# First layer's first key/value group in halves of 256 tokens, with one root for two norms and a second matmul product in place of an exchange by DMA

## Chip, cores and metric

One Trainium2 chip, one program on 8 cores, no communication between them. Cores 0 to 3 hold the first batch entry, cores 4 to 7 the second; within an entry all four cores repeat most of the work and each delivers every fourth token. The metric is the device time of the slowest core in microseconds (us).

## What is computed

The input `u` is (2, 1024, 128). A bidirectional state-space scan block comes first, then four transformer layers of width 128 with rotary grouped-query attention (16 query heads, 4 key/value groups, head width 64) and 8 experts. Cut to the joint that matters here:

```python
x = _layernorm(u + scan_block(u))              # per token: (x - mean) / sqrt(var + 1e-5)
for l in range(4):
    h = x * rsqrt(mean(x * x) + 1e-5) * ln1_w[l]
    q, k, v = h @ wq[l], h @ wk[l], h @ wv[l]
    q = q * cos + rot_half(q) * sin            # rot_half: [-second half, first half] of each head
    k = k * cos + rot_half(k) * sin
    x = clip(x + softmax(q @ k.T / 8 + causal) @ v @ wo[l]);  x = clip(x + experts(x))
return _layernorm(x + ffn(x))
```

## The kernel before, in words

The scan block ends with four output products (`s_so`), by pairs of 128-token tiles from the middle outward (`tiles_done(p)` is the tiles 3-p and 4+p). VectorE adds each pair to `x` (L1346) and takes its mean and variance (`moments`: L1332, L1333, L1334), GpSimd raises the variance to -1/2 (`root`, L813), VectorE normalises the tiles in place (`normalise`, L1337).

The layers follow as a list of slots, written out by hand, that all five instruction streams walk in the same order. A slot holds one main unit (the scores of one head for one tile of 128 queries, or half an expert) and at most one side event. `FIRST[0]` is the slot of the first unit of layer 0, here called slot 0; tables such as `POSITIONS_FIRST` place the side events relative to it, negative ones ahead of it. The side events are `norm` (root mean square of 512 tokens: squares L1385, root L813, scaling L1398), `tr` (four transposes L1800, then ScalarE writes `hT` L1004 and its rounded part `h_hi` L1006, and VectorE the remainder `h_lo` L1418), `qk` (one product of 128 rows by 512 tokens, for K or a pair of query heads), `v` (values of two tiles, L1817), and `x1` (selection of the core's own tokens for the end). Every side event passes through the same PSUM bank (`side_bank`).

Products that must be exact are split: `split_product` multiplies high by high, high by low and low by high (L1786 to L1788), with `qk_high` and `qk_low` splitting the weights of one group. A `qk` event is finished by the rotation, whose `rot_half` exchanges blocks of 32 partitions:

```python
for n in range(P // ROT):                # 4 DMAs on SyncE's queue, L736
    sp.dma_start(rb[to, i % 2, 0:w], q_sb[fr, i % 2, 0:w]).then_inc(s_swap[i % 2], 16)
```

The steps of one item are: product on TensorE, copy to `q_sb` by ScalarE (L1028), 4 DMAs to `rb`, cosine (L651), sine (L655) and addition (L1441) by VectorE, the high part by ScalarE (`high`, L1035) and the low part by VectorE (`low`, L1449 for K, L1456 twice for queries). The three numbers beside a `qk` entry are the slots, counted from the product, of cosine, high part (the sine and the addition one slot earlier) and low part.

`scores` (L1877, L1878) waits for the low parts of its K and its queries; then VectorE masks the scores and takes their maximum (`maximum`, L1469), ScalarE takes the exponential (L1070), TensorE transposes (L1894) and multiplies by the values (L1917). The first units use tile 1 of the queries and 256 keys, and the next four tile 3 and 512 keys.

## Time and profile before

| | us |
|---|---|
| median of 3 runs (lowest to highest) | 1362.31 (1361.35 to 1367.13) |
| the profiled execution, its own time | 1367.49 |
| its span on the slowest core (core 6) | 1365.8 |
| TensorE busy on core 6 | 1244.5 (91% of the span) |
| VectorE busy | 955.5 (70%) |
| ScalarE busy | 984.2 (72%) |
| GpSimd busy | 123.8 (9%) |

All views below are of core 6 unless a core is named. Times in them count from the first instruction of the core. "PEclk" is the granted clock of TensorE as a share of full speed (1.00 is 2.4 GHz, 0.50 is 1.2 GHz; a value between them is a mix over the stretch). A row of the timeline gives start, duration, engine, line and operation, and in brackets how long its engine had been idle and who released it.

### The profile page before, as it was taken

The numbers are of one execution on the slowest core, as the hardware profiler recorded it, in microseconds if no ns is written. First come the engines' busy times: TensorE is split into PE (matmuls) and PEld (weight loads), VectorE is DVE, ScalarE is ACT, GpSimd is POOL, SyncE is SP. The second block draws the span as 40 slices with busy tenths as digits, with TensorE's granted clock in tenths as the row PEclk, the third lists the DMA queues.
The fourth block names the chain that finished last, engine by engine and source line by source line (L and its number), as shares of the span: only waits on it lengthen the run. The fifth ranks groups of instructions, "written<-read, shape, count | busy, mean of one in ns | idle before, by whom it ended". The sixth has DMA issues, their size and how long they took to land.

```text
span 1365.8 us, 25404 instructions; the slowest of 8 cores (1354.2 to 1365.8 us)
## 1 busy us (share of the span) xinstructions
PE 1244.5 (91%) x8163; PEld 988.4 (72%) x8163; DVE 955.5 (70%) x2345; ACT 984.2 (72%) x2453; POOL 123.8 (9%) x136
## 2 busy tenths in 40 slices
PE   8895999999999988989999999899999999988987
PEld 4763777777778866677777788667777778876766
...
GB/s 128 2 1 90 46 56 45 31 20 30 13 18 43 64 99 43 48 46 18 19 29 10 29 55 88 64 56 45 27 20 24 24 13 44 49 75 39 44 12 28
DMA packets 36225, 55.85 MB, mean 41 GB/s; under 512 B 7808, under 2 KB 17024, under 8 KB 35584
## 3 DMA queue, kind: packets, MB, share of 16 engines
...
## 4 chain that ended last, share of the span: by engine, by line
PE 58%; DVE 17%; issue 15%; ACT 7%; DMA 1%; SPq 1%; POOL 1%; ACTq 0%; DVEq 0%; POOLq 0%
PE ps_o L1917 13%; PE ps_t L1894 10%; PE ps_s L1877 7%; PE ps_s L1878 5%; PE ps_t L1952 4%; PE ps_s L1786 3%; ACT arena L1070 3%; PE ps_s L1788 3%; PE ps_s L1787 3%; DVE ps_s L1469 3%; PE ps_o L1844 2%; DVE qs L1456 2%; DVE arena L1189 2%; DVE arena L655 1%; DVE arena L1441 1%
## 5 line engine op out<-in xcount | busy, mean ns | idle before, releaser
L1469 DVE CUSTOM_DVE_ANT_0 ps_s<-ps_s,masks 128x1024 f32<-128x1024 f32 (+7 forms) x416 | 320.6, 783 | 93.0 <-PE ps_s L1878 91.9
L1047 ACT ACTIVATE arena<-ps_t 128x512 f32<-128x512 f32 (+3 forms) x624 | 294.4, 516 | 108.0 <-PE ps_t L1894 107.2
L1070 ACT ACTIVATE arena<-ps_s,negmax 128x1024 f32<-128x1024 f32 (+7 forms) x416 | 321.8, 774 | 39.0 <-DVE negmax L1469 36.2
L1894 PE MATMUL ps_t<-ident,arena 128*128 128x128 f32 x1920 | 284.4, 277 | 8.0 <-ACT arena L1047 3.6
L1877 PE MATMUL ps_s<-k_hi,qs 128*128 128x512 f32 (+2 forms) x624 | 243.8, 394 | 24.8 <-ACT arena L1070 20.4
L1894 PEld LDWEIGHTS ps_t<-ident,arena 128*128 128x128 f32 x1920 | 223.8, 142 | 52.2 <-issue 30.0
L1917 PE MATMUL ps_o<-arena 128*64 128x256 f32 x1920 | 232.1, 387 | 5.5 <-issue 5.2
L1878 PE MATMUL ps_s<-k_lo,qs 128*128 128x512 f32 (+2 forms) x624 | 215.0, 354 | 0.0
L1917 PEld LDWEIGHTS ps_o<-arena 128*64 128x64 f32 x1920 | 132.3, 137 | 77.9 <-issue 23.0
L1877 PEld LDWEIGHTS ps_s<-k_hi,qs 128*128 128x128 f32 x624 | 119.9, 192 | 71.0 <-issue 49.9
L1506 DVE TENSOR_TENSOR arena<-arena,ps_s 128x512 f32<-128x512 f32 (+1 forms) x112 | 72.4, 647 | 97.1 <-ACT arena L1084 92.9
L1878 PEld LDWEIGHTS ps_s<-k_lo,qs 128*128 128x128 f32 x624 | 120.2, 193 | 12.5
L864 POOL TENSOR_TENSOR x<-x,arena 128x512 f32<-128x512 f32 x48 | 62.8, 1308 | 644.6 <-ACT arena L1098 644.6
L1084 ACT ACTIVATE arena<-ps_s 128x512 f32<-128x512 f32 (+1 forms) x112 | 63.3, 570 | 61.8 <-PE ps_s L1788 61.5
L1786 PE MATMUL ps_s<-h_hi,wg_hi 128*128 128x512 f32 (+1 forms) x224 | 92.1, 411 | 16.0 <-DVE wg_lo L1580 9.0
L1952 PEld LDWEIGHTS ps_t<-arena 128*128 128x128 f32 x832 | 101.1, 192 | 5.1 <-DVE arena L1506 1.2
L1952 PE MATMUL ps_t<-arena 128*128 128x128 f32 x832 | 102.6, 276 | 0.2
L1493 DVE TENSOR_TENSOR arena<-ps_o,r_out 128x256 f32<-128x256 f32 x104 | 44.0, 423 | 75.2 <-PE ps_o L1917 58.4
L1098 ACT ACTIVATE arena<-ps_t,comb 128x128 f32<-128x128 f32 x208 | 59.7, 368 | 48.1 <-PE ps_t L1952 48.1
L1070 ACT ACTIVATION_READ_ACCUMULATOR arena<-ps_s,negmax 128x1 f32 x416 | 93.1, 224 | 0.0
L1788 PE MATMUL ps_s<-h_hi,wg_lo 128*128 128x512 f32 (+1 forms) x224 | 86.4, 386 | 0.0
L1787 PE MATMUL ps_s<-h_lo,wg_hi 128*128 128x512 f32 (+1 forms) x224 | 86.3, 385 | 0.0
...
## 6 DMA issues: line engine op xcount, KB each, us to landing
...
```

The lines of the kernel that those rows point to most:

```text
L1047: act.activation(prob_t[:, quad, p, hh, k0:k1, :], ps_t[:, ch % 2, 0:(k1 - k0) * P].rearrange("p (k n) -> p k n", n=P), ACT.Copy).then_inc ...
L1070: act.activation(prob[:, n % R_PROB, 0:w], scores_of(n, 0, w), ACT.Exp, scale=-1.0, bias=negmax[:, n % R_ROW:n % R_ROW + 1], accum_out=row ...
L1469: dve.tensor_tensor_reduce(out=scores_of(n, 0, w), in0=scores_of(n, 0, w), in1=mask, scale=1.0, scalar=3e38, op0=ALU.add, op1=ALU.min, acc ...
L1506: dve.tensor_tensor(a_t[:, yi % 2, fh, 0:n], sg[:, m % 2, 0:n], bank(m % 2 * 2 + 1)[:, 0:n], ALU.mult)\
L1786: pe.matmul(dst, w_hi, hi, start=True, stop=False)
L1787: pe.matmul(dst, w_hi, lo, start=False, stop=False)
L1788: return pe.matmul(dst, w_lo, hi, start=False, stop=True)
L1877: pe.matmul(dst, q, k_hi[:, g, k0 * P:k0 * P + w], start=True, stop=False)
L1878: ins = pe.matmul(dst, q, k_lo[:, g, k0 * P:k0 * P + w], start=False, stop=True)
L1894: ins = pe.transpose(ps_t[:, ch % 2, k % CT * P:(k % CT + 1) * P], prob[:, n % R_PROB, k * P:(k + 1) * P], ident[:, :])
L1917: ins = pe.matmul(head_rows(j)[hh * HD:(hh + 1) * HD], v_all[:, kt, g * HD:(g + 1) * HD], prob_t[:, j % 2, :, hh, kt, :], start=(kt == 0), ...
L1952: ins = pe.matmul(bank(4 + yi % 2)[:, t * P:(t + 1) * P], a_t[:, yi % 2, fh, t * P:(t + 1) * P], wd[:, e, fh * P:(fh + 1) * P], start=(fh ...
```

## The change

Everything up to the first units of layer 0 is rearranged; the items that are handled apart are called pieces.

1. **One root for two norms.** For the first four tiles VectorE computes `both_var` = var (1 + eps) + eps², whose power -1/2 is the layer norm followed by the root mean square norm. GpSimd takes it for one tile at a time (`root_both`, ahead of `root`), VectorE writes the normalised tile straight to `hn` (L1503), TensorE transposes it. The in-place normalisation of `x` (eight tiles) goes to GpSimd. The event `norm` 0 of the first half of the tokens is gone.
2. **Halves.** `h_hi`, `h_lo` and the three items of group 0 (K, queries 1, queries 2) are made for 256 tokens at a time: `PIECES` are (K, Q1, Q2) of tokens 0 to 255, then of 256 to 511. The first units need the first three only.
3. **A second product.** The weights' columns are exchanged within each head (`exchange`, ScalarE, during the scan, into `wg_hi` and `wg_lo`, which are idle until the experts), and each piece is two split products in two banks, so the rotation reads both from PSUM and no DMA and no copy is needed.
4. **Moved.** `qk_split` 0 goes into the scan; `v` 1, `x1` 1 and the items of groups 1 and 2 go behind slot 0:

```diff
-    ("qk_split", 0): -57, ("norm", 0, 0): -30, ("x1", 1): -26, ("tr", 0, 0): -20,
-    ("qk", 0, 0, 0): (-13, 2, 5, 6), ("qk_split", 1): -13, ("qk", 0, 2, 0): (-10, 1, 2, 6),
-    ("qk", 0, 1, 0): (-9, 3, 4, 5), ("v", 1): -8, ("qk", 1, 1, 0): (-1, 3, 5, 6), ("qk_split", 2): 0,
-    ("qk", 1, 0, 0): (2, 1, 5, 6), ("v", 0): 3, ("qk", 1, 2, 0): (5, 2, 3, 6), ("x1", 0): 6,
-    ("qk", 2, 0, 0): (7, 1, 7, 9), ("qk", 2, 1, 0): (15, 1, 7, 8), ("qk", 2, 2, 0): (18, 3, 6, 9),
+    ('qk_split', 1): -2,
+    ('v', 0): 3,
+    ('v', 1): 5,
+    ('qk', 1, 1, 0): (7, 3, 4, 5),
+    ('qk_split', 2): 6,
+    ('qk', 1, 0, 0): (8, 1, 4, 5),
+    ('norm', 0, 1): 8,
+    ('x1', 0): 9,
+    ('qk', 1, 2, 0): (11, 2, 4, 5),
+    ('tr', 0, 1): 12,
+    ('x1', 1): 14,
+    ('qk', 2, 0, 0): (13, 1, 4, 5),
...
+OPENING = [(-5, -6, -6, -3), (-5, -4, -4, -2), (-4, -4, -3, -2), (-3, -3, -1, 0), (-1, 1, 1, 2), (-1, 1, 2, 2)]
+PIECE_BANKS = [(0, 1), (2, 3), (4, 5), (7, 6), (4, 5), (7, 6)]
...
+            def root_both(p):
+                t = CT - 1 - p
+                pool.wait_ge(s_var, NT // 2 + p + 1)
+                pool.tensor_tensor(both_rstd[:, t:t + 1], both_var[:, t:t + 1], neg_half[:, t:t + 1], ALU.pow)\
+                    .then_inc(s_pow1, 1)
...
+            for p in range(NT // 2):
+                pool.wait_ge(s_oh1, p + 1)
+                pool.wait_ge(s_pow, NT // 2 + p + 1)
+                for t in range(NT)[tiles_done(p)]:
+                    ins = pool.tensor_scalar(x[:, t, :], x[:, t, :], mean_var[:, t, 0:1], rstd[:, t:t + 1],
+                                             ALU.subtract, ALU.mult)
+                ins.then_inc(s_x, 1)
...
+                if v == 8:
+                    qk_high(0)
+                if v == 9:
+                    act.wait_ge(s_qhi, 1)
+                    exchange(0, s_swhi)
+                if v == 10:
+                    act.wait_ge(s_qlo, 1)
+                    exchange(1, s_swlo)
...
+            def piece_rotate(i):
+                what, cols = PIECES[i][0], piece_cols(i)
+                plain, other = (bank(b)[:, 0:HW] for b in PIECE_BANKS[i])
+                dve.wait_ge(s_op, 2 * i + 1)
+                dve.tensor_tensor(piece_ra[what][:, cols], plain, cos_t[:, cols], ALU.mult).then_inc(s_vs, 1)
+                dve.wait_ge(s_op, 2 * i + 2)
+                dve.tensor_tensor(piece_rb[what][:, cols], other, sin_t[:, cols], ALU.mult).then_inc(s_vs, 1)
+                vs[0] += 2
+                dve.wait_ge(s_vs, vs[0])
+                dve.tensor_tensor(piece_ra[what][:, cols], piece_ra[what][:, cols], piece_rb[what][:, cols], ALU.add)\
+                    .then_inc(s_orot, 1)
...
+            def piece_products(i):
+                what, half = PIECES[i]
+                cols, col = piece_cols(i), piece_col(i)
...
+                if half:
+                    pe.wait_ge(*((s_hh, 1), (s_orot, 3), (s_orot, 4))[what])
+                pe.wait_ge(s_ohl, 2 if what == 0 and half else half + 1)
+                for b, (w_hi, w_lo) in zip(PIECE_BANKS[i], ((wqk_hi, wqk_lo), (wg_hi, wg_lo))):
+                    split_product(bank(b)[:, 0:HW], w_hi[:, 0, col:col + P], w_lo[:, 0, col:col + P],
+                                  h_hi[:, cols], h_lo[:, cols]).then_inc(s_op, 1)
```

The four numbers of a piece in `OPENING` are the slots of its products, rotation, high part and low part.

On VectorE, ahead of the first unit of layer 0, this stands in the kernel before, from the fourth pair's variance to the first item's cosine (`L1571` and `L1573` are `qk_low`, `ISA hn,ssq` the squares):

```order
147 L1334 TENSOR_SCALAR var<-mean_var 128x2 [waits s_vs]
148 L1337 TENSOR_SCALAR x<-x,mean_var,rstd 128x128 [waits s_pow]
...
156 L1571 TENSOR_TENSOR wqk_lo<-wqkv,wqk_hi 128x256 [waits s_qhi,s_const,s_x]
...
158 L1385 ISA hn,ssq<-x 128x128
...
166 L1391 TENSOR_SCALAR var<-ssq 128x4 [waits s_sq]
167 L1398 TENSOR_TENSOR hn<-x,rstd 128x512 [waits s_pow]
168 L1418 TENSOR_TENSOR h_lo<-hT,h_hi 128x512 [waits s_sf]
...
171 L651 TENSOR_TENSOR arena<-arena,cos_t 128x512 [waits s_sf] x2
```

In the changed kernel the same place reads:

```order
153 L1483 TENSOR_SCALAR var<-mean_var 128x2
154 L1503 TENSOR_SCALAR hn<-x,mean_var,both_rstd 128x128 [waits s_pow1] x4
155 L1509 SCALAR_TENSOR_TENSOR h_lo<-ps_o,wlay,h_hi 128x256 [waits s_ohh0]
156 L1509 SCALAR_TENSOR_TENSOR h_lo<-ps_o,wlay,h_hi 128x256 [waits s_ohh1]
157 L1522 TENSOR_TENSOR arena<-ps_s,cos_t 128x256 [waits s_ohl,s_op,s_const]
158 L1524 TENSOR_TENSOR arena<-ps_s,sin_t 128x256 [waits s_op]
159 L1527 TENSOR_TENSOR arena<-arena 128x256 [waits s_vs]
```

Twenty-three instructions between variance and first rotation have become six, and the first rotation reads the product's banks.

On TensorE, around the first scores (`L2087`, `L2088`), the changed kernel has the products of pieces 4 and 5 directly ahead of the first four units, and the values of tiles 0 and 1 (`L2023`) ahead of the first unit with 512 keys:

```order
174 L1970 MATMUL ps_t<-h_hi,wqk_hi 128x256 [waits s_ohl,s_orot]
...
180 L1970 MATMUL ps_o<-h_hi,wqk_hi 128x256 [waits s_ohl,s_orot]
...
185 L1972 MATMUL ps_o<-h_hi,wg_lo 128x256
186 L2087 MATMUL ps_s<-k_hi,qs 128x256 [waits s_olo]
...
193 L2088 MATMUL ps_s<-k_lo,qs 128x256
194 L2106 MATMUL ps_t<-ident,arena 128x128 [waits s_orot,s_e]
...
196 L2023 MATMUL ps_o<-wlay,hT 128x256 [waits s_hh,s_orot]
...
198 L2087 MATMUL ps_s<-k_hi,qs 128x512 [waits s_e,s_olo]
```

Before, the item of group 1 stood directly ahead of the first scores, and those waited for the low parts of all of group 0:

```order
164 L1786 MATMUL ps_o<-h_hi,wqk_hi 128x512 [waits s_hl,s_qlo,s_sf]
165 L1787 MATMUL ps_o<-h_lo,wqk_hi 128x512
166 L1788 MATMUL ps_o<-h_hi,wqk_lo 128x512
167 L1877 MATMUL ps_s<-k_hi,qs 128x256 [waits s_lo]
...
174 L1878 MATMUL ps_s<-k_lo,qs 128x256
```

What moved: group 0 was 9 matmuls of 512 columns and is now 36 of 256, twice the columns; the first units stand behind all six pieces and ahead of every item of group 1.

## Rows read from the trace of the kernel before

**Rows 1.** Stages of core 6, busy time of each engine, clock, DMA

```profile
core 6: us, PE busy (x) PEld busy (x) DVE busy (x) ACT busy (x) POOL busy (x), PEclk, DMA share, GB/s
102.00:119.70 17.70, 9.72 (x52) 8.80 (x50) 11.89 (x48) 5.00 (x14) 3.83 (x5) 0.63 0.32 115
119.70:136.20 16.50, 8.63 (x16) 4.46 (x16) 9.96 (x16) 6.63 (x12) 0.00 (x0) 0.50 0.25 61
136.20:142.30 6.10, 5.79 (x21) 4.70 (x22) 4.63 (x15) 3.51 (x11) 0.00 (x0) 0.62 0.37 95
142.30:163.20 20.90, 18.50 (x111) 14.90 (x110) 18.55 (x58) 17.75 (x47) 1.38 (x1) 0.81 0.14 33
163.20:200.00 36.80, 35.62 (x222) 27.14 (x221) 31.46 (x95) 30.20 (x98) 0.00 (x0) 0.82 0.23 60
```

**Rows 2.** Span and mean granted clock of two cores

```profile
core 0: 1358.3 us, clock 0.974
...
core 6: 1365.8 us, clock 0.957
```

**Rows 3.** Timeline of core 6 from the last variance to the first product

```profile
110.54 0.17 DVE L1334 TENSOR_SCALAR var<-mean_var 128x2 f32<-128x2 f32 x1
...
110.79 0.72 POOL L813 TENSOR_TENSOR rstd<-var,neg_half 128x2 f32<-128x2 f32 x1 [0.92 <-DVE var L1334]
...
114.55 1.01 POOL L813 TENSOR_TENSOR rstd<-var,neg_half 128x4 f32<-128x4 f32 x1 [3.03 <-DVE var L1391]
...
116.43 1.09 PE L1800 MATMUL ps_o<-ident,hn 128*128 128x128 f32 x4 [1.54 <-DVE hn L1398]
...
118.85 0.69 DVE L1418 TENSOR_TENSOR h_lo<-hT,h_hi 128x512 fp32r<-128x512 f32 x1 [2.57 <-ACT h_hi L1006]
...
119.69 0.77 PE L1786 MATMUL ps_o<-h_hi,wqk_hi 128*128 128x512 f32 x1 [2.17 <-DVE h_lo L1418]
```

**Rows 4.** Timeline from the first product to the first scores

```profile
121.34 0.60 ACT L1028 ACTIVATE arena<-ps_o 128x512 f32<-128x512 f32 x1 [2.03 <-PE ps_o L1788]
121.97 15.74 SPq L736 DMA_DIRECT2D arena<-arena  x16
...
127.44 0.60 ACT L1028 ACTIVATE arena<-ps_o 128x512 f32<-128x512 f32 x1 [3.16 <-DVE arena L1441]
...
128.09 2.08 PE L1817 MATMUL ps_o<-wlay,hT 128*128 128x256 f32 x4 [2.11 <-ACT arena L1028]
...
131.87 0.69 DVE L655 TENSOR_TENSOR arena<-arena,sin_t 128x512 f32<-128x512 f32 x1 [0.59 <-DMA arena<-arena]
...
133.38 2.81 DVE L1456 TENSOR_TENSOR qs<-arena,qs 64x512 fp32r<-64x512 f32 x4
...
136.25 0.58 PE L1877 MATMUL ps_s<-k_hi,qs 128*128 128x256 f32 x1 [2.74 <-DVE qs L1456]
```

**Rows 5.** Timeline: nearest rows for operations of 256 columns

```profile
94.58 0.73 POOL L848 TENSOR_TENSOR arena<-arena 128x256 f32<-128x256 f32 x1 [1.90 <-DVE arena L1278]
...
100.63 1.54 ACT L987 ACTIVATE arena<-ps_s,arena 128x256 f32<-128x256 f32 x4
...
136.84 0.41 PE L1877 MATMUL ps_s<-k_hi,qs 128*128 128x256 f32 x1
...
137.06 0.41 PE L1878 MATMUL ps_s<-k_lo,qs 128*128 128x256 f32 x1
```

**Rows 6.** Two lines of VectorE in the scan: duration min/median/max in ns

```profile
L1284 DVE TENSOR_TENSOR arena<-arena,hn x14: 416/424/1077, 63.0 to 99.4; 128x256 f32<-128x256 f32 x14
...
L1272 DVE TENSOR_TENSOR hn<-ps_o,arena x14: 410/417/418, 62.5 to 98.9; 128x256 f32<-128x256 f32 x14
```

**Rows 7.** Timeline of ScalarE at two units of the scan

```profile
78.81 1.14 ACT L969 ACTIVATE arena<-ps_s,arena 128x128 f32<-128x128 f32 x4 [1.26 <-PE ps_s L1724]
...
82.12 1.14 ACT L969 ACTIVATE arena<-ps_s,arena 128x128 f32<-128x128 f32 x4 [2.17 <-PE ps_s L1724]
```

**Rows 8.** Timeline behind slot 0: maxima of slots 4 and 16, a norm, a split

```profile
142.28 0.69 DVE L1469 CUSTOM_DVE_ANT_0 ps_s<-ps_s,masks 128x512 f32<-128x512 f32 x1
...
147.80 1.38 POOL L813 TENSOR_TENSOR rstd<-var,neg_half 128x4 f32<-128x4 f32 x1 [32.25 <-DVE var L1391]
...
163.16 0.70 DVE L1469 CUSTOM_DVE_ANT_0 ps_s<-ps_s,masks 128x512 f32<-128x512 f32 x1 [0.56 <-PE ps_s L1878]
...
169.66 0.42 DVE L1571 TENSOR_TENSOR wqk_lo<-wqkv,wqk_hi 128x256 fp32r<-128x256 f32 x1 [1.65 <-ACT wqk_hi L1117]
170.00 0.28 DVE L1573 SCALAR_TENSOR_TENSOR wqk_lo<-wqkv,wqk_hi 128x128 fp32r<-128x128 f32 x1
```

More of the change, by code:

```diff
@@ L112 @@
 POSITIONS_FIRST = {
[5 rows of a table removed]
-    ("qk_split", 3): 19, ("qk_split", 4): 20,
-}
+    ('qk_split', 0): -57,
+    ('qk', 2, 1, 0): (15, 1, 7, 8),
+    ('qk', 2, 2, 0): (18, 3, 6, 9),
+    ('qk_split', 3): 19,
+    ('qk_split', 4): 20,
+    ('qk_split', 1): -2,
[10 more added lines that the diff above has]
+    ('qk', 2, 0, 0): (13, 1, 4, 5),
+}
+HW = CW // 2
+PIECES = [(what, half) for half in range(2) for what in range(3)]
+OPENING = [(-5, -6, -6, -3), (-5, -4, -4, -2), (-4, -4, -3, -2), (-3, -3, -1, 0), (-1, 1, 1, 2), (-1, 1, 2, 2)]
+PIECE_BANKS = [(0, 1), (2, 3), (4, 5), (7, 6), (4, 5), (7, 6)]
+IN_OPENING = [("norm", 0, 0), ("tr", 0, 0)] + [("qk", 0, what, 0) for what in range(3)]
 def make_schedule():
@@ L281, in own_cols, with pieces_at, splits_of @@
     return slice(halves[0] * P, (halves[-1] + 1) * P)
+def pieces_at(k, stage):
+    return [i for i in range(len(PIECES)) if FIRST[0] + OPENING[i][stage] == k]
+def splits_of(l, w, c):
+    return NORM.get((l, w, c), -1) + 2
 def item_width(what):
@@ L961, in tile_squares, with qk_high, exchange @@
                 ins.then_inc(s_ssq, 1)
+            def qk_high(i):
+                act.wait_ge(s_wqkv[i % 2], 16 * (i // 2 + 1))
+                done = [ev for ev in ITEMS if qkv_of(ev) == i - 2]
+                if done:
+                    act.wait_ge(s_side, SIDE[done[-1]] + 1)
+                elif i == 2:
+                    act.wait_ge(s_op, 2 * len(PIECES))
+                act.activation(wqk_hi[:, i % 2, 0:QW], wqkv[:, i % 2, 0:QW], ACT.Copy)
+                act.activation(wqk_hi[:, i % 2, QW:], wqkv[:, i % 2, QW:], ACT.Copy, scale=-HD ** -0.5).then_inc(s_qhi, 1)
+            def exchange(part, signal):
+                for a in range(2):
+                    ins = act.activation(swapped[part][:, :, a, :], straight[part][:, :, 1 - a, :].bitcast(F32), ACT.Copy)
+                ins.then_inc(signal, 1)
             for v in range(NV):
@@ L1331, in moments @@
                 for t in range(NT)[tiles]:
-                    step(dve.bn_stats(bn[:, t % 2, :], src[:, t, :]))
-                    step(dve.bn_aggr(mean_var[:, t, :], bn[:, t % 2, :]))
+                    ins = dve.bn_stats(bn[:, t % 2, :], src[:, t, :])
+                step(ins)
+                for t in range(NT)[tiles]:
+                    ins = dve.bn_aggr(mean_var[:, t, :], bn[:, t % 2, :])
+                step(ins)
+                if src is x:
+                    t = tiles.start
+                    dve.tensor_scalar(both_var[:, t:t + 1], mean_var[:, t, 1:2], 1.0 + EPS, EPS * EPS, ALU.mult, ALU.add)
                 dve.tensor_scalar(var[:, tiles], mean_var[:, tiles, 1], EPS, None, ALU.add).then_inc(s_var, 1)
@@ new lines, in open_low @@
+            def open_low(half):
+                cols = slice(half * HW, (half + 1) * HW)
+                dve.wait_ge(s_ohh[half], 1)
+                dve.scalar_tensor_tensor(out=h_lo[:, cols], in0=bank(7 - half)[:, 0:HW], scalar=wlay[:, 0, 0:1],
+                                         in1=h_hi[:, cols].bitcast(F32), op0=ALU.mult, op1=ALU.subtract)\
+                    .then_inc(s_ohl, 1)
+            open_low(0)
+            open_low(1)
+            dve.wait_ge(s_ohl, 2)
+            dve.sem_inc(s_hl, 1)
```

147 lines of the change are left out of this document (119 added, 28 removed).

## The prediction

> **What bounds the kernel now.** I read the cores' spans first: core 6 is the slowest, 7.5 us behind core 0, at a mean clock of 0.957 against 0.974 [rows 2]. So the sum is made on core 6. Then the busy times by stage. From 102 to 136.2 us, between the scan and the first scores, no engine is busy more than two thirds of the time, and TensorE's clock is granted at 0.50: a chain of single steps [rows 1]. From 142.3 us, where the units have 512 keys, TensorE is busy 18.5, VectorE 18.6 and ScalarE 17.8 of 20.9 us. The time of the opening comes off the end one for one as long as the work behind it keeps its pace, and that stage has little room for work pushed into it.
>
> The timeline gives the opening's two parts. From the last variance to the first product it takes 110.71 to 119.69 us: normalise, squares, a second root, scaling, transposes, three writes [rows 3]. From the first product to the first scores it takes 119.69 to 136.25 us: three items one behind another through a copy, 4 DMAs and their landing, the second item's exchange alone 127.44 to 131.87, and four low parts of 0.70 us at the end [rows 4].
>
> **The change, step by step.**
>
> *From variance to first product.* Fewer waits between the statistics save about 0.4 us (the gaps they close lie between 0 and 0.2 us for each of the last pairs), so the last variance stands at 110.3. The root of one column is not in the trace; two columns take 0.72 and four 1.01 us [rows 3], so it lies between 0 and 0.72, and by the line through both rows it is nearest 0.57. With about 0.2 us from semaphore to start that is 111.1. Then one tile of 128 columns is scaled, an estimated 0.3 from 0.42 for 256: 111.4. Four transposes take 1.09 [rows 3]; two of them, one already done, 0.5: 111.9. ScalarE's write of 128x256 from PSUM takes 0.39 (1.54 for 4) [rows 5]: 112.35. VectorE's low part, 0.42 like other 128x256 operations with a PSUM input [rows 6]: 112.8. Before it was 119.69. **Gain 6.9.** The weights, split and exchanged in the scan, are long ready.
>
> *From first product to first scores.* At the half clock, matmuls of 256 columns start 0.21 to 0.22 us apart [rows 5], so a split product takes 0.64 and a piece 1.28. Before, three matmuls of 512 (twice 0.21 or 0.43 each) were followed by ScalarE 1.65 us after the first began [rows 3, 4], which leaves 0.36 for latency; piece 0's two banks are ready at 113.8 and 114.45. A rotation is three VectorE operations of 0.42, the next of which can start 0.34 after the last when it needs no result (169.66 to 170.00) [rows 8]: 1.1 us. A low part of K is 0.35, of a query pair 0.7 (half of the 0.70 each of [rows 4], twice). VectorE in its order: rotations 0, 1, 2 end at 115.25, 116.35 and 117.4, low part 0 at 117.75, rotation 3 at 118.8, low parts 1 and 2 at 120.2. TensorE: pieces 0 to 3 until 117.9, piece 4 (which needs rotation 2, done) until 119.2, piece 5 until 120.5. Only then the first scores, which stand behind them in the queue; their low part 1 is done at 119.5. So TensorE's 36 matmuls, double the columns, set this end. Before it was 136.25. **Gain 15.7 in all**, 8.8 of it here.
>
> *Slots 0 to 3.* Rotations 4 and 5 and three low parts (4.0 us of VectorE) stand among the first four maxima. Rotation 5 ends at about 124.7; only then may the values of tiles 0 and 1 use the side bank, and their matmuls, 2.08 us at this clock [rows 4], stand ahead of the first scores with 512 keys. These start at about 126.8, and the maximum of slot 4 at 127.8 instead of 142.28 [rows 8]. Gain 14.5: **1.2 lost**.
>
> *Slots 4 to 16.* VectorE was busy 18.55 of 20.9 us here [rows 1]. Of the items' work it had 8.3 us (by count of operations of 0.61 to 0.70) and gets 8.1: group 1 comes in, but the low part of its second query pair and the rotation of group 2's K move out behind slot 16. The split of weights 2 comes in, 0.6. The norm of the second half had a sine and an addition behind its squares, which covered part of GpSimd's 1.38 us root [rows 8]; now only a short reciprocal stands there: 1.0 more idle. ScalarE takes three more copies (about 1.9 us), hidden in its 3.1 us of idle. **1.4 lost**, from −0.2 + 0.6 + 1.0. Costs of nothing here: the item `x1` 1 and `v` 1 on TensorE (about 3 us), covered by VectorE's pace; without that cover they cost 3.
>
> *Behind slot 16.* The 2.6 us of VectorE's work pushed out lands in a stretch where VectorE is busy 31.5 of 36.8 us [rows 1] and waits 1.65 us for ScalarE at one place [rows 8]. Bounds 0 and 2.6, I take **1.3 lost**.
>
> *In the scan.* ScalarE's six new operations (some 0.7 us in each of three units) lie in idle of 1.26 to 2.17 us [rows 7]; without it they would cost 2.1. VectorE's two new ones, 0.6 us, stand directly ahead of a product it was about to make: 0 to 0.6, **0.3 lost**.
>
> *The normalising of x on GpSimd.* Its 128x256 operation takes 0.73 us [rows 5], so eight of 128x128 from 112 on end before 118, and the first reader comes near 131. But there may be a toll on VectorE. The same addition in the scan, L1284, takes 416 to 424 ns mostly and 1077 at worst, while L1272, one input of which is in PSUM, never exceeds 418 [rows 6]. The Trainium skill, page "SBUF — State Buffer", section "Who interferes with whom", says that a VectorE instruction with two SBUF inputs and a GpSimd instruction that reads SBUF exclude each other for a whole instruction. The trace agrees with it at 1077 against 418. By that rule the additions of rotations 0 and 1 could each be held, 0.6 us each by the row, and the sum below would be 1.2 smaller; by the median row it is as it stands. I keep the median, as the matmuls, not VectorE, end the stretch last, and leave 1.2 to the range.
>
> *Sum:* 15.7 − 1.2 − 1.4 − 1.3 − 0.3 = 11.5, and I take 11.0 for the queue time of the exchanges under their shorter lags (below). The profiled execution took 1367.5 by itself, 1.7 over its span, and 5.2 more than the median, so I take differences only: 1356.5 in its place, and **1351.3** against the median of 1362.3.
>
> **The rivals.**
>
> *The whole opening is kept.* Speaking for it: waits of 0.56 and 1.65 us in the stage behind [rows 8] show that VectorE isn't its only bound, and TensorE may have its full clock sooner, as it works steadily from 112.8 on. Then 15.7 less at most 0.7: 1347.3.
>
> *The exchanges come out of hiding.* The four DMAs of an item take SyncE some 2.5 us to issue and land about 2 us later: 4.43 us from copy to sine, 16 issues in 15.74 us [rows 4]. The items of group 1 and the K of group 2 now stand at slots 7, 8, 11 and 13 with the sine three slots behind each, at 1.7 us a slot (20.9 for 12). If all four hold VectorE for 1.5 us, 6 more are lost: 11.5 − 6 = 5.5, or 1356.8. Against it: the first two only lack about 0.5 us by this count, and that half microsecond is in my sum.
>
> *Slower: TensorE stays at half clock.* The clock was 0.50 through the whole opening and rose only in the stage after the first scores, 0.62 on average in 136.2 to 142.3 and 0.81 behind it, where TensorE was busy 5.8 of 6.1 us and then 18.5 of 20.9 [rows 1]. In the changed kernel, slots 0 to 3 wait for VectorE's pieces, and TensorE does about 4 of 6 us. If that kept the clock at 0.50, each us of matmul behind it would grow by 0.81/0.50 − 1 = 0.62. The 54 us of TensorE up to 200 us [rows 1] would grow by 33 and the kernel would end near 1362.3 − 11 + 33 = 1384. It decides once some 30 us of matmul run at half clock (18 us lost against the 11 gained, for over 0.5% slower). The Trainium skill, page "TensorE: Matmul & The Clock Gate", section "What's actually happening", says that the throttled state is the default and activity releases it, and the rows agree: 0.50 while TensorE was busy 8.6 of 16.5 us, 0.81 while it was busy 18.5 of 20.9. Against it: the units from slot 4 on are as dense as before, and 0.81 came with them.
>
> *The change doesn't bring the pieces forward.* The halves only help if the first scores wait for the first half. By my count they wait for all six products. If VectorE were faster or TensorE slower than I take, the end would move only with TensorE: each 10% of piece time is 0.8 us. This is a size, not another case.
>
> **How the numbers follow.** A measurement of this kernel tells about 0.5% (6.8 us) from no change, so faster means below 1355.5. My sum with its bounds (13.5 to 7.5) holds 0.60: about 1348.8 to 1354.8. The whole opening kept: 0.20. The exchanges exposed: 0.14. Half clock: 0.04. The remaining 0.02 are disturbances either way. Faster: 0.60 + 0.20 + 0.04 of the exposed case = 0.84; same: 0.11; slower: 0.05. The range reaches to the kept opening and to the exposed exchanges: 1345.5 to 1357.
>
> **What the profile of the changed kernel would show.** First piece product near 112.8 us on core 6, first scores (L2087) near 120.5 behind the last product of piece 5 rather than behind a low part; no DMA between the experts' weights and slot 8; the maximum of slot 4 near 127.8, that of slot 16 near 150 (163.16 − 13.1), and from the second layer on the same distances as before, about 11 us earlier. GpSimd's eight operations on x should end before 118, and L1527 should be 0.42 us but for one or two. I am wrong if TensorE's clock is below 0.8 behind slot 8, if sines wait for DMA in slots 10 to 16 by more than 1 us each, or if the first scores stand at 123 or later, which would mean that VectorE's chain, not TensorE, ends the opening.

## The result and the profile after

The changed kernel takes **1353.24 us** (median of 8 runs, 1350.88 to 1358.80), the kernel before 1362.83 on the same chip; the ratio is **0.9934, 95% interval 0.9915 to 0.9954**. That is 9.0 us (6.3 to 11.6), where 11.0 was forecast, and 1353.24 lies inside the forecast range of 1345.5 to 1357.

The cores' spans of the profiled execution, against [rows 2]:

```profile
core 0: 1345.6 us, clock 0.984
...
core 3: 1349.2 us, clock 0.977
...
core 6: 1347.7 us, clock 0.983
```

Whatever the kernel, some cores are granted a clock of 0.81 for 100 us and more where others have 1.00: cores 4 to 7 in the execution of [rows 2] (from some 40 to 199 us), two cores in those of v_behind and late_splits, four in that of second_root. So every distance below counts from the end of the last variance ahead of the layers, as the median of the eight cores in one execution. The columns are the first product of group 0, the first scores, the start of the maximum of slots 0 to 32, and of slot 127, the last of the first layer; all in us, for every kernel of this study:

| | product | scores | 0 | 4 | 8 | 12 | 16 | 20 | 32 | 127 | ratio to before, interval |
|---|---|---|---|---|---|---|---|---|---|---|---|
| before | 9.0 | 25.5 | 26.4 | 31.6 | 41.7 | 47.2 | 52.4 | 59.5 | 77.0 | 293.2 | |
| after | 2.8 | 10.2 | 11.6 | 17.6 | 23.3 | 32.7 | 40.6 | 49.8 | 66.7 | 282.7 | 0.9934 (0.9915–0.9954) |
| one_root_alone | 4.2 | 21.5 | 22.3 | 27.5 | 37.4 | 43.0 | 50.1 | 56.9 | 73.8 | 289.7 | 0.9978 (0.9965–0.9991) |
| whole_width | 3.2 | 12.8 | 17.5 | 22.0 | 27.0 | 36.4 | 44.1 | 53.3 | 70.2 | 286.2 | 0.9965 (0.9947–0.9983) |
| x_on_vector | 3.8 | 11.3 | 12.7 | 18.9 | 24.1 | 34.9 | 42.9 | 52.1 | 69.1 | 285.0 | 0.9956 (0.9932–0.9981) |
| two_matmuls | 2.8 | 9.7 | 11.1 | 17.4 | 23.1 | 32.4 | 40.3 | 49.5 | 66.4 | 282.3 | one time only |
| scores_first | 2.8 | 9.1 | 10.5 | 17.8 | 23.1 | 33.5 | 42.3 | 51.5 | 68.4 | 284.3 | 0.9965 (0.9945–0.9986) |
| keep_warm | 2.8 | 10.3 | 11.7 | 17.6 | 22.9 | 33.4 | 42.6 | 51.8 | 68.7 | 284.6 | 0.9944 (0.9911–0.9977) |
| v_behind | 2.8 | 10.3 | 11.7 | 17.9 | 24.7 | 34.3 | 41.8 | 51.1 | 68.0 | 283.9 | 0.9957 (0.9919–0.9994) |
| late_splits | 2.8 | 10.2 | 11.1 | 17.8 | 23.4 | 33.0 | 40.5 | 48.1 | 66.7 | 282.2 | 0.9928 (0.9892–0.9965) |
| second_root | 2.8 | 10.4 | 11.8 | 17.9 | 23.6 | 33.8 | 42.3 | 51.5 | 68.7 | 285.0 | 0.9934 (0.9900–0.9967) |
| no_exchange | 2.8 | 10.3 | 11.7 | 17.7 | 23.3 | 32.6 | 40.6 | 49.8 | 66.8 | 282.7 | one time only |
| x1_later | 2.8 | 10.2 | 11.6 | 17.7 | 23.3 | 33.1 | 40.2 | 49.8 | 70.0 | 286.8 | 0.9970 (0.9958–0.9982) |
| three_relieved | 2.8 | 10.3 | 11.7 | 17.8 | 23.3 | 34.2 | 42.5 | 52.1 | 71.1 | 287.9 | 0.9977 (0.9968–0.9986) |

The cores of one row lie at most 0.9 us apart at the first scores and 1.2 to 4.2 at slot 127 (the changed kernel: 282.2 to 284.8), so differences of some tenths there say nothing. By the timed ratios, the intervals of one_root_alone, x1_later and three_relieved lie clear of the changed kernel's; those of the other variants overlap it.

The gain is made at the first scores (15.3 us), is 14.0 at slot 4, 9.7 at slot 20 and 10.5 at slot 127. It isn't kept whole behind the first layer: counted in the same way it is 9.7 at slot 255, the last of the second layer, 8.8 at slot 383, the last of the third, and 8.4 at the end of the program. Two stretches of core 6, from the variance to slot 4 and from there to slot 20, columns as in [rows 1]. Before:

```profile
110.71:142.28 31.57, 17.57 (x49) 11.69 (x50) 19.80 (x53) 12.18 (x28) 1.73 (x2) 0.54 0.36 111
142.28:170.20 27.92, 25.52 (x152) 19.63 (x150) 23.73 (x72) 23.48 (x66) 1.38 (x1) 0.81 0.14 34
```

After:

```profile
103.76:121.35 17.59, 11.81 (x57) 9.28 (x58) 15.04 (x45) 8.42 (x23) 7.48 (x10) 0.85 0.31 119
121.35:153.18 31.83, 26.91 (x170) 20.45 (x169) 27.09 (x79) 26.75 (x75) 1.02 (x1) 0.97 0.21 48
```

The third number, VectorE's, says where the gain comes from: its work over both stretches fell only from 43.5 to 42.1 us, its idle time from 16.0 to 7.3. The work that used to fill gaps of the opening (19.8 to 15.0) moved behind slot 4 (23.7 to 27.1), ScalarE's likewise (23.5 to 26.8), and there the stretch grew by 3.9 us and VectorE's idle time stayed about the same (4.2, then 4.7). The clock of core 6 in this stretch, 0.81 before and 0.97 after, isn't what makes it longer: in the kernel before, cores 0 to 3, with a clock of 0.92 to 1.00 in slots 4 to 16, took 27.1 to 28.0 us for slots 4 to 20, core 6 27.9.

The timeline of the opening in the changed kernel, core 6, answers to [rows 3, 4]:

```profile
103.67 1.27 DVE L1503 TENSOR_SCALAR hn<-x,mean_var,both_rstd 128x128 f32<-128x128 f32 x4
103.84 0.72 POOL L888 TENSOR_TENSOR both_rstd<-both_var,neg_half 128x1 f32<-128x1 f32 x1 [0.17 <-DVE var L1483]
...
105.42 0.48 ACT L1239 ACTIVATE h_hi<-ps_o,wlay 128x256 fp32r<-128x256 f32 x1 [0.20 <-PE ps_o L1977]
105.94 0.88 DVE L1509 SCALAR_TENSOR_TENSOR h_lo<-ps_o,wlay,h_hi 128x256 fp32r<-128x256 f32 x2 [0.99 <-ACT h_hi L1239]
106.56 0.55 PE L1970 MATMUL ps_s<-h_hi,wqk_hi 128*128 128x256 f32 x1 [1.24 <-DVE h_lo L1509]
107.65 0.42 DVE L1522 TENSOR_TENSOR arena<-ps_s,cos_t 128x256 f32<-128x256 f32 x1 [0.84 <-PE ps_s L1972]
...
111.65 0.39 PE L1970 MATMUL ps_t<-h_hi,wqk_hi 128*128 128x256 f32 x1 [0.76 <-DVE arena L1527]
...
113.09 1.74 DVE L1540 TENSOR_TENSOR qs<-arena,qs 64x256 fp32r<-64x256 f32 x4
113.99 0.38 PE L2087 MATMUL ps_s<-k_hi,qs 128*128 128x256 f32 x1
```

From 107.65 us to the first maximum at 115.40 VectorE has no pause over 0.2 us. TensorE does wait for it: the product at 111.65 for a rotation, 0.76 us, and the next one 0.47.

### The profile page after: what moved, and what is told of

Its sections match the earlier page's. It is cut to its first block, busy times and chain, and to the rows that moved or that the text cites. A ratio compares the mean times of both kernels' runs of the same rounds, so it can differ in the third digit from the quotient of the medians.

```text
span 1349.2 us, 25473 instructions; the slowest of 8 cores (1345.6 to 1349.2 us)
## 1 busy us (share of the span) xinstructions
PE 1232.4 (91%) x8190; PEld 980.8 (73%) x8190; DVE 951.2 (71%) x2350; ACT 986.0 (73%) x2461; POOL 131.1 (10%) x147
## 4 chain that ended last, share of the span: by engine, by line
PE 58%; DVE 16%; issue 15%; ACT 8%; DMA 1%; POOL 1%; SPq 0%; ACTq 0%; DVEq 0%; POOLq 0%
PE ps_o L2131 12%; PE ps_t L2106 10%; PE ps_s L2087 7%; PE ps_s L2088 6%; PE ps_t L2166 5%; PE ps_s L1970 3%; ACT arena L1182 3%; PE ps_s L1972 3%; PE ps_s L1971 3%; DVE ps_s L1658 2%; PE ps_o L2050 2%; DVE arena L1319 2%; DVE arena L704 1%; DVE qs L1645 1%; DVE arena L1630 1%
## 5 line engine op out<-in xcount | busy, mean ns | idle before, releaser
L2087 PE MATMUL ps_s<-k_hi,qs 128*128 128x512 f32 (+2 forms) x624 | 242.7, 392 | 20.9 <-ACT arena L1182 19.6
L2088 PE MATMUL ps_s<-k_lo,qs 128*128 128x512 f32 (+2 forms) x624 | 213.8, 352 | 0.0
L2131 PEld LDWEIGHTS ps_o<-arena 128*64 128x64 f32 x1920 | 131.3, 136 | 78.0 <-issue 23.7
L2087 PEld LDWEIGHTS ps_s<-k_hi,qs 128*128 128x128 f32 x624 | 118.5, 190 | 66.9 <-issue 48.3
L2088 PEld LDWEIGHTS ps_s<-k_lo,qs 128*128 128x128 f32 x624 | 118.8, 190 | 12.8
```

Of the source, the lines that this page charges most:

```text
L2087: pe.matmul(dst, q, k_hi[:, g, k0 * P:k0 * P + w], start=True, stop=False)
L2088: ins = pe.matmul(dst, q, k_lo[:, g, k0 * P:k0 * P + w], start=False, stop=True)
L2131: ins = pe.matmul(head_rows(j)[hh * HD:(hh + 1) * HD], v_all[:, kt, g * HD:(g + 1) * HD], prob_t[:, j % 2, :, hh, kt, :], start=(kt == 0), ...
```

## The experiments: what the parts are worth

**one_root_alone**, put on the kernel before:

```diff
-            ins = normalise(x, t)                       # VectorE, eight tiles, ahead of the norm
+            dve.tensor_scalar(hn[:, t, :], x[:, t, :], mean_var[:, t, 0:1], both_rstd[:, t:t + 1], ...)
+            # GpSimd: root_both, then the eight tiles of x; norm (0, 0) is gone; ("x1", 1): -26 -> 14
```

> The first part alone, put on the kernel before: one root gives the scale of the first norm (both_rstd), VectorE writes hn from it at once, GpSimd normalises x behind it; the first group is still made by whole items with the DMA exchange, in their old slots (only the x1 matmuls of slot -26 stand in slot 14, since they would hold the transposes until GpSimd is done). Theory: the opening is two stretches in series, so this one keeps its own share: first transposes-and-product 6 us earlier against the end of the last variance (9.0 to about 3), product to first scores still 16.5 us, so first scores about 19.5 us behind the variance, and about 6 us less at the end, ratio 0.9955. Rival: the second part does nearly all of it, since the exchange's DMA would have waited anyway, and this part alone brings under 3 us at the end (ratio over 0.998).

First scores 21.5 (4.0 earlier), slot 127 3.5 earlier, ratio 0.9978: between theory and rival, nearer the rival. It isn't 6 us, because without the halves the four transposes, two writes of 512 columns and one low part still stand in series (product at 4.2 in place of 2.8), and behind it the items took 0.8 us more: on core 0 the sines waited 3.3 us for the exchange's DMAs, before 2.6.

Then the moved `x1` 1 took some of it back: slot 12 is 4.3 us earlier than before, slot 16 only 2.3. On all eight cores VectorE waited 2.45 us for the scores of slot 16 (before 0 to 0.57), since TensorE's product ahead of them waited for the side bank until ScalarE had copied `x1` out (`x_own`). Core 6:

```profile
150.02 1.06 PE L1848 MATMUL ps_o<-x,select 128*128 128x128 f32 x8
...
152.73 0.50 PE L1824 MATMUL ps_o<-h_hi,wqk_hi 128*128 128x512 f32 x1 [1.54 <-ACT x_own L1039]
...
154.19 0.70 DVE L1507 CUSTOM_DVE_ANT_0 ps_s<-ps_s,masks 128x512 f32<-128x512 f32 x1 [2.45 <-PE ps_s L1916]
```

So the 3.5 us are what the first part brings together with this move, and of the gain at slot 127 (10.5) the second part adds 7.0. What the first part is worth without the move, no run shows; by what slot 16 lost against slot 12 it would be some 2 us more, an estimate.

**whole_width**, three pieces of 512 tokens:

```diff
-PIECES = [(what, half) for half in range(2) for what in range(3)]
+PIECES = [(what, half) for half in range(1) for what in range(3)]    # banks (0, 1), (2, 3), (4, 5)
```

> The changed kernel with three pieces of 512 tokens in place of six of 256 (k, then the two query pairs; all else as in it). If VectorE's operations set both the first scores and the slots behind them: first scores about 2 us later (12.2 us behind the variance, where the changed kernel has 10.2), but by slot 4 VectorE has done 9.7 us of rotations and low parts (14 of 0.69) in place of 11.8 (28 of 0.42), so slot 4 stands at the same 17.6 us within 0.5, and the end is equal within 1 us: the halves carry nothing. Rival, the count of my prediction: the halves are worth their earlier start, about 1 to 2 us at slot 4 and behind it, ratio about 0.995 in place of 0.9934.

The theory fell, and the rival's 1 to 2 us were too few. VectorE did do less (14 wide operations for 28 narrow), but slot 4 came 4.4 us later and slot 127 3.5. VectorE's timeline on core 6 shows it waiting at every change of hands:

```profile
108.66 0.69 DVE L1522 TENSOR_TENSOR arena<-ps_s,cos_t 128x512 f32<-128x512 f32 x1 [1.87 <-PE ps_s L1972]
109.86 0.69 DVE L1524 TENSOR_TENSOR arena<-ps_s,sin_t 128x512 f32<-128x512 f32 x1 [0.52 <-PE ps_s L1972]
...
115.17 1.39 DVE L1540 TENSOR_TENSOR qs<-arena,qs 64x512 fp32r<-64x512 f32 x2 [0.73 <-ACT qs L1253]
...
119.94 1.39 DVE L1540 TENSOR_TENSOR qs<-arena,qs 64x512 fp32r<-64x512 f32 x2 [0.80 <-ACT qs L1253]
```

Against this order halves are worth 3.5 us, by filling waits, not by saving work. Part of it is my order, in which the last piece stood ahead of the first maximum; how much, no run shows.

**x_on_vector**, the eight operations on `x` on VectorE behind `hn`:

```diff
-                    ins = pool.tensor_scalar(x[:, t, :], x[:, t, :], mean_var[:, t, 0:1], rstd[:, t:t + 1], ...)
+                    ins = normalise(x, t)               # VectorE, ahead of open_low
```

> The changed kernel with the eight operations that normalise x back on VectorE, directly behind the four that write hn. One-for-one theory: they cost 8 x 0.28 = 2.2 us ahead of the low part of h, first scores at 12.4 us behind the variance, and 2 us more at the end. Rival: the wait of VectorE of 1.45 us ahead of the maximum of slot 6, where TensorE sets the time, takes most of it up; slot 4 is 2 us later and slot 8 only 0.5 us. The other operations of VectorE in the opening keep their 0.42 us each, whichever engine normalises x; if a port shared with GpSimd had cost something, the additions of L1527 would be shorter by 0.05 us or more each.

2.1 us of operations moved the first scores by 1.1, because 0.99 of them fit into VectorE's wait for `h_hi`; slot 4 was 1.3 and slot 8 only 0.8 later, near what the rival said. But then slot 12 lost 2.2 and slot 127 2.3: on seven of eight cores a sine of slots 10 to 12 now waited 0.4 to 1.3 us for its DMA. So the end came out near the theory's 2 us, and not for its reason. The toll of the port is seen at the same time. VectorE's addition of two SBUF inputs with GpSimd at work (after), then without it (x_on_vector), and GpSimd's operation in one_root_alone; count: min/median/max in ns, on core 5, core 5 and core 6:

```profile
L1527 DVE TENSOR_TENSOR arena<-arena x6: 425/426/517, 109.7 to 119.4; 128x256 f32<-128x256 f32 x6
```
```profile
L1526 DVE TENSOR_TENSOR arena<-arena x6: 424/425/426, 110.2 to 120.0; 128x256 f32<-128x256 f32 x6
```
```profile
L873 POOL TENSOR_SCALAR x<-x,mean_var,rstd x8: 788/793/1244, 106.4 to 112.9; 128x128 f32<-128x128 f32 x8
```

One of the three additions that ran beside GpSimd took 0.09 us longer (on cores 2 and 3 two of them did, on core 7 one by 0.03), and three of GpSimd's eight operations in one_root_alone 0.20, 0.45 and 0.42, each beside an operation of VectorE with two inputs in SBUF; without GpSimd no addition took over 426 ns on any core. The rule of the Trainium skill, page "SBUF — State Buffer", section "Who interferes with whom", has the two contend for one read port. The runs agree in kind, and the toll on the opening was about 0.1 us, not the 1.2 that I kept for it in the range.

## The experiments: what sets the first scores

**two_matmuls**:

```diff
-                    split_product(bank(b)[:, 0:HW], w_hi..., w_lo..., h_hi[:, cols], h_lo[:, cols]).then_inc(s_op, 1)
+                    pe.matmul(..., w_hi, h_hi[:, cols], start=True, stop=False)       # no w_hi x h_lo
+                    pe.matmul(..., w_lo, h_hi[:, cols], start=False, stop=True).then_inc(s_op, 1)
```

> The changed kernel without one of the three matmuls of each product of the opening (the one with the low part of h), 24 in place of 36; the result lacks that term. If VectorE's chain of rotations and low parts sets the first scores, only the first rotation comes earlier, by one matmul for the plain and one for the exchanged product, and first product to first scores goes from 7.4 to about 7.0 us. If TensorE's matmuls set it, as my prediction said, it goes to about 5.7 us (8 of the 24 matmuls ahead of the first scores at 0.21 us fall away).

First product to first scores went from 7.4 to 6.9 us (6.7 to 7.4 on the cores), and not to 5.7. A third of TensorE's matmuls gone gave 0.5: VectorE's chain sets this end.

**scores_first**:

```diff
-OPENING = [..., (-3, -3, -1, 0), (-1, 1, 1, 2), (-1, 1, 2, 2)]
+OPENING = [..., (-3, 0, 1, 1), (0, 1, 1, 2), (0, 1, 2, 2)]
```

> The changed kernel with the opening's order changed: the rotation of the fourth piece (k, second half) stands behind the first maximum on VectorE, where it stood ahead of the low part of the first query piece, and the products of the last two pieces stand behind the scores of slots 0 and 1 on TensorE. Theory (VectorE's chain sets the first scores, VectorE's sum of work sets slot 4): first scores 1.2 us earlier (9.0 us behind the variance in place of 10.2), first maximum 1.2 us earlier, and slot 4, by which all the same work must be done, stays at 17.6 within 0.3; the end stays too. Rival, the reading by which an earlier first score is worth its time: slot 4 and the end come 1 us earlier as well.

First scores 9.1 and first maximum 10.5, each 1.1 earlier, slot 4 at 17.8: as the theory said, the first scores by themselves are worth nothing. What no theory had is that slots 12 and 16 came 0.8 and 1.7 later (below).

## The experiments: where 4 us were lost between slots 4 and 20

**keep_warm**. The clock fell to half once more, behind the pieces, on all eight cores. On core 0 TensorE had not a single matmul from 116 to 118 us; from 118 to 120 it was busy 1.25 us, still at 1.00, and then the clock fell:

```profile
116.00:118.00 2.00, 0.00 (x0) 0.00 (x0) 1.97 (x9) 0.56 (x2) 0.00 (x0) 1.00 0.34 97
...
120.00:122.00 2.00, 1.85 (x6) 1.26 (x5) 1.93 (x6) 1.18 (x5) 0.00 (x0) 0.63 0.00 0
122.00:124.00 2.00, 2.00 (x9) 1.65 (x8) 1.57 (x6) 1.93 (x7) 0.00 (x0) 0.52 0.00 0
```

```diff
+                        if k == FIRST[0] + 2:
+                            for _ in range(18):
+                                pe.matmul(scores_of(3, 0, 2 * P), qs[:, 0, 0, 0:P], k_hi[:, 0, 0:2 * P], start=True, stop=True)
                         scores(UNIT[u] + 1)
```

> The changed kernel with 18 more matmuls of 128x256 between the scores of slots 2 and 3, into the bank that the scores of slot 3 then overwrite; they fill the 2.2 us in which TensorE waits for the rotations of the last two pieces. Theory: it is that idle time after which the granted clock goes back to half at 120 us; with it filled, the clock stays at 1.0, scores(4), v(1) and scores(6) take about half as long, VectorE's wait of 1.2 to 1.45 us ahead of the maximum of slot 6 falls under 0.3 us, and all from slot 6 on comes 1.2 us earlier. Rival: the clock falls all the same, or the wait is for something else, and slot 6 stays at 20.9 us behind the variance.

The same two stretches with the gap filled:

```profile
120.00:122.00 2.00, 1.76 (x9) 1.17 (x8) 1.92 (x6) 1.18 (x5) 0.00 (x0) 1.00 0.00 0
122.00:124.00 2.00, 1.22 (x6) 1.07 (x7) 1.41 (x6) 2.00 (x8) 0.00 (x0) 1.00 0.00 0
```

The fall is gone on all eight cores, so the idle time had cost the clock. But slot 6 came only 0.5 us earlier: `v` 1 now waited 0.86 us for ScalarE's copy of `v` 0 out of the side bank. And all eight cores then had a sine wait 0.5 to 1.7 us for a DMA; slot 20 was 2.0 later than in the changed kernel.

**v_behind**:

```diff
-    ('v', 1): 5,
+    ('v', 1): 6,
```

> The changed kernel with the second product of values, v(1), in slot 6 in place of 5, so that TensorE makes scores(6) ahead of it. In the changed kernel v(1) took 1.13 to 1.21 us at the half clock between scores(4) and scores(6), for which VectorE waited 1.2 to 1.45 us. Theory: maximum of slot 6 comes 1.1 us earlier, and slots 8 to 20 the same. Rival: ScalarE, busy for 5.25 of 5.48 us there, copies v(1) out later and its exponentials with it, and VectorE gets its wait back by slot 8.

Slot 6 came at 19.8 against 20.9, the 1.1 us of the theory; slot 8 at 24.7 against 23.3. The rival was right: the next item's product waited 0.9 to 1.4 us for the side bank.

**second_root**:

```diff
+                    dve.sem_inc(s_var, 1)
+                    return                       # ahead of the 4 squares and var of norm (0, 1), which are left out
+                # GpSimd: rstd[4:8] = both_var ** -0.5 * rstd * var, ready for the scaling
```

> The changed kernel with the one root carried to the second group too: the four squares, the mean and the root that norm (0, 1) makes in slot 8 are left out, since GpSimd has worked out the same scale from both_var and the first root. It takes 1.04 us of VectorE's work (four squares 0.21 each, their sums, var) and the wait of 0.38 us for the root out of slots 8 to 9. If VectorE's work decides when slot 20 comes, as the sums of the traces say (42.1 of 49.4 us busy), slot 12 and all behind it come 1.0 to 1.4 us earlier, ratio about 0.9924. Rival: the time reappears as a wait for the exchange's DMA or for the weights of slot 20, and slot 20 gains under 0.4 us.

Some 1.3 us of VectorE's work and wait were taken out (0.9 and 0.38) and slot 12 came no earlier (33.8; 33.1 on the best core against 32.5). The waits came back for scores (0.87 for 0.36) and, on six cores, for the DMA (0.3 to 1.2). The ratio is that of the changed kernel. VectorE's sum of work is not what sets these slots.

**no_exchange**, second_root without these DMAs:

```diff
-                        sp.dma_start(rb[to, i % 2, 0:w], q_sb[fr, i % 2, 0:w]).then_inc(s_swap[i % 2], 16)
+                        sp.sem_inc(s_swap[i % 2], 16 * (P // ROT))       # up to slot 18; the sine reads q_sb
```

> The kernel second_root without the exchange's DMAs of the first layer's items up to slot 18: the product with the sine reads the copy of the product as it is, and SyncE issues nothing for them; these items' rotations are then not those of the reference. Theory: in second_root the 1.4 us taken from VectorE came back because two items' eight transfers, 0.63 us apart on SyncE's queue, land no sooner than their sines want them (waits of 0.3 to 1.2 us on six cores); without them slot 12 comes at 31.5 and slot 20 at 48.4 us behind the variance or earlier. Rival: TensorE's queue (scores behind items' products and transposes) sets these slots, the waits of VectorE for scores grow in place of the DMA's, and slot 20 stays over 50.

Slot 12 at 32.6 and slot 20 at 49.8, to 0.1 us the changed kernel's, with 0.9 us less work on VectorE and no DMA: the rival was right, if not in its "over 50". The chain of the changed kernel that ended last shows what is left, core 0, start and length:

```profile
129.20 0.43 PE ps_o L1970
...
130.13 0.61 ACT arena L1140
130.78 1.16 PE ps_o L2016 x8
131.94 0.18 PE ps_s L2087
...
133.61 0.67 ACT arena L1182 x2
...
139.22 0.59 ACT h_hi L1115
139.85 0.50 PE ps_o L1970
```

Product, copy, `x1`, scores, transposes, exponential, `h_hi`, next product: TensorE and ScalarE by turns, tied by the one side bank. From 144.6 us on VectorE stands in this chain too. Up to there VectorE and the DMA stand beside it with some tenths of a us to spare. The landing is seen on the one core of the changed kernel where the DMA had nothing to spare (core 4):

```profile
136.52 0.69 DVE L704 TENSOR_TENSOR arena<-arena,sin_t 128x512 f32<-128x512 f32 x1 [1.56 <-DMA arena<-arena]
```
```profile
L804 SPq DMA_DIRECT2D arena<-arena x10: 507/590/592, 128.6 to 137.5; - x10
...
DMA to landing us min/median/max: 1.9/2.0/3.5
```

Two items' eight transfers take 8 x 0.63 = 5.0 us to issue, and one that lands after 3.5 in place of 2.0 us holds the sine.

In slots 12 to 16 there is a second loss, on some cores of nearly every kernel: 7.0 to 7.9 us at a clock of 1.00, and mostly 8.3 to 9.5 (7.2 to 10.4 at the ends) where the stretch has 0.62 to 0.90. The same kernel, no_exchange, on core 0 and on core 2:

```profile
138.00:140.00 2.00, 0.91 (x7) 0.67 (x7) 1.92 (x8) 2.00 (x6) 0.00 (x0) 1.00 0.00 0
140.00:142.00 2.00, 1.68 (x11) 1.55 (x12) 1.67 (x7) 1.60 (x5) 0.00 (x0) 1.00 0.02 4
```
```profile
138.00:140.00 2.00, 0.58 (x4) 0.35 (x3) 1.93 (x8) 2.00 (x7) 0.00 (x0) 1.00 0.02 4
140.00:142.00 2.00, 2.00 (x10) 1.82 (x10) 1.29 (x5) 1.00 (x4) 0.00 (x0) 0.59 0.00 0
```

On core 2 TensorE had been busy 0.58 us in the two ahead, and its clock fell to half; on core 0 it kept 1.00. The four slots took 9.5 against 7.9 us. The busy time of those two us alone doesn't tell the two cases apart: core 0 of the changed kernel had 0.58 us as well and kept its clock:

```profile
138.00:140.00 2.00, 0.58 (x5) 0.34 (x4) 1.93 (x7) 2.00 (x6) 0.00 (x0) 1.00 0.36 82
140.00:142.00 2.00, 2.00 (x15) 1.87 (x16) 1.67 (x6) 1.47 (x5) 0.00 (x0) 1.00 0.22 49
```

The changed kernel has the fall on core 4 (0.80, 8.6 us), scores_first on six cores, keep_warm on six. That is where these two lost their slots 12 to 20. A sine's wait for its DMA stood ahead of it on four of the six cores and on all six; but no_exchange has the fall on three cores without any such wait. So that a wait here is paid again in clock is likely, not shown. The page "TensorE: Matmul & The Clock Gate" of the Trainium skill, section "What's actually happening", has activity release the throttle; both falls in the changed kernel agree: TensorE was busy 0.00 us from 116 to 118 ahead of the one on core 0, and 0.00 from 138 to 140 ahead of the one on core 4.

**late_splits**:

```diff
-                    qk_low(SLOTS[k]["qk_split"])           # VectorE, all layers
+                    qk_low(SLOTS[k - 1]["qk_split"])       # and ('qk_split', 1): -2 -> 2
```

> The changed kernel with the low part of each split of query and key weights one slot behind its high part on VectorE (all layers), and with the first split from slot -2 to 2. Theory: 0.63 us leave VectorE's queue ahead of the first maximum (first maximum 1.4 us behind the first scores becomes 0.8), and VectorE's waits of 0.45 and 1.09 us for the high parts, near slots 6 and 20, are gone: 1.5 us by slot 20, and of the 2.8 us of such waits in the whole program most, so 2 to 2.5 us at the end. Rival: work put off is not work saved; the first maximum comes 0.6 us earlier, slot 6 does not, and the product that needs the low part waits on TensorE in place of VectorE.

First maximum 0.5 earlier, slot 20 1.7 earlier at 48.1, slot 32 at 66.7 as ever: taken back by a wait of 1.85 us for an exponential just behind slot 20. At slot 127 0.5 us are left (282.2), where the theory had 2 to 2.5. The ratio, 0.9928, can't be told from 0.9934.

**x1_later**:

```diff
-    ('x1', 0): 9,      ('x1', 1): 14,
+    ('x1', 0): 22,     ('x1', 1): 84,
```

> The changed kernel with the two groups of x1 matmuls (eight each, 1.16 us of TensorE's queue, and a copy of 0.27 us on ScalarE) moved from slots 9 and 14, where the change had put them, to slots 22 and 84. Since taking VectorE's work (second_root) and the exchange's DMA (no_exchange) away left slot 20 at 49.8 us, the chain through slots 8 to 13 should be TensorE's queue (9.3 of 9.5 us busy between slots 8 and 12) and ScalarE's behind it. Theory: with 1.16 us less in slot 9 and in slot 14, slot 12 comes 0.3 to 1.0 us earlier (the second item's sine stands 0.1 us behind the landing of its exchange, so not all of it) and slot 20 1 to 1.7 us earlier. Rival: three chains lie within 0.5 us of each other and relieving one alone gives nothing, as with the other two: slot 20 stays within 0.4 us of 49.8, or loses by waits for the DMA.

Slots 12 and 20 hardly moved (33.1, 49.8), as the rival said. On cores 4 to 7 a sine now waited 1.2 to 2.0 us for its DMA. On cores 0 to 3, whose sines waited 0.3 us at most, slot 16 came 0.5 to 1.2 us earlier (39.6 to 39.9 for 40.4 to 40.8) and slot 20 0.1 to 0.8 (49.2 to 49.5 for 49.6 to 50.0): a little is gained where the DMA lets it. And the 1.16 us of matmuls cost 3.3 at their new place (slot 32 at 70.0 for 66.7): TensorE waited there for ScalarE's copy of `x1`, and then VectorE twice for TensorE, whose clock was 0.50 from 162 to 164 us. Core 2:

```profile
160.15 2.66 PE L2050 MATMUL ps_o<-wo,arena 128*128 128x128 f32 x16 [3.06 <-ACT x_own L1126]
...
162.85 0.69 DVE L1597 TENSOR_TENSOR x<-ps_o,x 128x512 f32<-128x512 f32 x1 [0.85 <-PE ps_o L2050]
...
166.46 0.42 DVE L1682 TENSOR_TENSOR arena<-ps_o,r_out 128x256 f32<-128x256 f32 x1 [2.30 <-PE ps_o L2131]
```

Place decides: 4.1 us gained by the ratio are left of 9.0.

**three_relieved**, x1_later and second_root and:

```diff
+                    for n in range(P // ROT // 2, P // ROT):            # GpSimd, up to slot 18
+                        pool.dma_start(rb[to, i % 2, 0:w], q_sb[fr, i % 2, 0:w]).then_inc(s_swap2[i % 2], 16)
```

> x1_later and second_root together, and half of each exchange's transfers up to slot 18 issued from GpSimd's queue in place of SyncE's: less work for TensorE, VectorE and the transfers' queue at once. If the three chains of slots 8 to 20 are balanced, this gives what each alone did not: slot 20 at 48.3 us behind the variance or earlier, 1.5 us less at the end, ratio 0.9922. Rival: a transfer from GpSimd's queue takes longer to issue than the 0.63 us of SyncE's, the sines of slots 10 to 13 wait for it, and slot 20 stands at 49.8 or later.

No sine waited for a DMA on any core. But in GpSimd's queue the first item's transfers stood ahead of the scale for the second half, and the scaling waited 2.2 to 2.9 us for it on all cores. Core 1:

```profile
131.80 0.69 DVE L1608 TENSOR_TENSOR hn<-x,rstd 128x512 f32<-128x512 f32 x1 [2.80 <-POOL rstd L975]
```

Slot 12 at 34.2. So whether the three chains relieved together would give 1.5 us stays open, and so does what splitting the queue gives by itself. No kernel here is faster than the changed one by more than the measurement's uncertainty.

## Why the prediction was right or wrong

- *Variance to first product:* 2.5 us forecast, 2.8 measured, before 9.0. The root of one column took 0.55 (0.57 estimated), but the last one, on which the chain waits, 0.72; it started 0.08 us behind the variance and not 0.2, so that the two misses cancel, by luck. The 0.3 are the write of `h_hi` (0.48 for 0.39), the low part (0.49 for 0.42) and 0.14 from its end to the product, which had no term.
- *First product to first scores:* 7.7 forecast, 7.4 measured, **and the step behind it was wrong**: "TensorE's 36 matmuls, double the columns, set this end". It is VectorE's chain (two_matmuls). My count had both at nearly the same time, low part 1 at 119.5 and the products at 120.5; the half clock that I took for the whole opening ended at about 109.3 us, some 3 us into the pieces, and so TensorE fell out of the race. That first scores came 10.2 us behind the variance, as forecast, is luck: low part 1, which I had counted at 9.2 us, ended at 10.2, as a rotation took 1.1 to 1.4 us and not 1.1, and the low part of a query pair 0.87 and not 0.7. "First scores at 123 or later" was the wrong test for this: VectorE's chain can end the opening and be on time.
- *Slots 0 to 3:* 1.2 lost forecast, 1.3 measured.
- *Slots 4 to 16:* 1.4 lost forecast, 2.2 measured. VectorE's work grew by 0.6 on core 0 (18.6 to 19.2), forecast 0.4; its idle time by 1.2, forecast 1.0, but not where I put it: the wait for the norm's root is 0.38 us, and 1.45 stand ahead of slot 6, behind the fallen clock and `v` 1. I had called `v` 1 covered. So had I `x1` 1; on cores 0 to 3 of x1_later, without it, these slots took 22.0 us in place of 22.9.
- *Behind slot 16:* 1.3 forecast; 2.1 lost by slot 20, 1.5 by slot 32, 1.3 by slot 127.
- *The scan:* on cores 0 to 3 the last variance came 0.5 us earlier by the median (before, these cores spread over 1.3 us), forecast 0.1.
- *Sum:* 11.0 forecast; slot 127 and the scan give 10.5 + 0.5. But "from the second layer on the same distances as before" missed: 8.4 of the 10.5 are left at the end of the program, and with the scan's 0.5 that is the 9.0 (6.3 to 11.6) of the timed runs. The sum had no term for these 2 us, and what takes them is open. The spans of core 6, 1365.8 and 1347.7, lie 18 apart because of its lower clock before.
- *The rivals:* the whole opening was not kept, but two of the others are there in small: half clock for 3 to 7 us around 121, not for 30 us of matmuls; and an exchange exposed for 1.56 us, on one core of eight. I had given both as cases by themselves, and not asked what one does to the other.
- *The price of half clock* was misread. I took the 0.81 behind the first scores for what denser work brings. But core 6 had 0.81 in every 10 us from 140 to 190, and core 0 was granted 1.00 with less to do; core 6 first:

```profile
140.00:150.00 10.00, 8.50 (x42) 7.17 (x42) 8.81 (x26) 7.91 (x21) 1.38 (x1) 0.81 0.21 49
```
```profile
140.00:150.00 10.00, 6.60 (x46) 5.03 (x44) 9.57 (x29) 8.65 (x22) 1.38 (x1) 1.00 0.20 47
```
